# Attention rows loaded by groups of two head pairs, two value products moved behind a branch, and a scratch slot kept longer, in a four-layer kernel on one core

## What was changed

The product rows of q and k are loaded by groups of two pairs instead of halves of four pairs; each transfer is half as large and there are twice as many. Ahead of the branch only group 1 is loaded, and group 2, 3 and 0 behind it. The order of heads in the projected q and k, and the constant matrix of the bound, follow the new grouping. Chunk 1's high and low parts of q and k come in a row ahead of other work. The values of chunks 2 and 3 are computed behind the branch, in bank 7, and VectorE copies both. TensorE branches on `flag` first to the usual path; the general path stands behind it and has a copy of the usual one after it. The repeated small matmuls (`keep_clock`) go. The memory of `x` serves as a slot until the twelfth group, and the asides move to later groups.

```diff
-KEEP = 4
...
-        rows_loaded = [[[sem(f"{m}_rows_loaded{n}_{side}") for side in range(2)] for m in "qk"] for n in range(NCH)]
+
+        rows_loaded = [[[sem(f"{m}_rows_loaded{n}_{g}") for g in range(G)] for m in "qk"] for n in range(2)]
+        rows_loaded += [[[s for s in (sem(f"{m}_rows_loaded{n}_0"), sem(f"{m}_rows_loaded{n}_2")) for _ in range(2)]
+                         for m in "qk"] for n in range(2, NCH)]
...
-        X_BACK = 8
-
-
-        DONE_AT, TAKEN_AT = 8, 9
-        ASIDE = {9: (0, 0), 10: (0, 1), 12: (0, 2), 13: (1, 0), 14: (1, 1), 15: (1, 2)}
+        X_BACK = 12
+
+
+        ASIDE = {(12, 8): (0, 0), (12, 12): (0, 1), (13, 8): (0, 2), (13, 12): (1, 0), (14, 8): (1, 1), (15, 8): (1, 2)}
         ASIDES = 3
-        assert all(ends[k].i >= TAKEN_AT for k in ASIDE)
+        assert all(ends[k].i > i for k, i in ASIDE)
...
-            k = (0, 0, 1, 2)[i % 4]
+            k = (1, 0, 2, 0)[i % 4]
...
-        ROW_LOADS = 16 * PRODUCTS
+        ROW_LOADS = [16 * PRODUCTS * (1 if n < 2 else 2) for n in range(NCH)]
...
-            def product_rows(n, m, side):
+            def product_rows(n, m, g):
                 dst, order = ((qr, (0, 1, 0, 1)), (kr, (0, 0, 1, 1)))[m]
-                wait_zeroed(n, m, (side,))
+                wait_zeroed(n, m, (g // 2,))
                 for i, ready in enumerate((hi_ready, parts_ready)):
                     sp.wait_ge(ready, 2 * n + m + 1)
                     for r in range(PRODUCTS):
                         if order[r] == i:
-                            sp.dma_start(dst[n][PROD_ROW + r:P:STRIDE, PAIRS // 2 * side:PAIRS // 2 * (side + 1), :].bitcast(F32),
-                                         parts[n][m][i][SIDE * side:SIDE * (side + 1), :]).then_inc(rows_loaded[n][m][side], 16)
+                            sp.dma_start(dst[n][PROD_ROW + r:P:STRIDE, 2 * g:2 * (g + 1), :].bitcast(F32),
+                                         parts[n][m][i][P // G * g:P // G * (g + 1), :]).then_inc(rows_loaded[n][m][g], 16)
...
             for n, m in FIRST:
                 constant_rows(n, m)
             for n, m in FIRST:
-                product_rows(n, m, 0)
+                product_rows(n, m, ORDER[0][1])
 
 
             sp.wait_ge(branched, 1)
-            for n, m in FIRST:
-                product_rows(n, m, 1)
+            for g in (2, 3, 0):
+                for n, m in FIRST:
+                    product_rows(n, m, g)
             copy_constants(1, 0, 1, 0)
             copy_constants(1, 2, NCH, 0)
             copy_constants(1, 2, NCH, 1)
             for n, m in ((0, 0), (2, 0), (2, 1)):
                 constant_rows(n, m)
-                for side in range(2):
-                    product_rows(n, m, side)
+                for g in range(G):
...
             for m in range(2):
                 constant_rows(NCH - 1, m)
-                for side in range(2):
-                    product_rows(NCH - 1, m, side)
+                for g in range(G):
+                    product_rows(NCH - 1, m, g)
...
                 take_high(n, 0)
-                if n == 0:
+                if n < 2:
                     take_high(n, 1)
                 if n + 1 < NCH:
                     take_xt(n + 1)
-                if n:
+                if n >= 2:
                     take_high(n, 1)
-                if n % 2 == 0:
+                if n == 0:
...
                     take_values(n)
...
+                if unit.n == 3:
+
+                    act.wait_ge(v_psum, NCH)
...
+            def copy_values(n, bank):
+                return nc.vector.tensor_copy(vaug[:, tiles(n), 0:H * V1].rearrange("p t (h v) -> p t h v", h=H)[:, :, :, 0:HD],
+                                             ps[:, bank, :].rearrange("p (t h v) -> p t h v", t=TPC, h=H))
+
+            def take_values(n, bank):
                 dve.wait_ge(v_psum, n + 1)
-                nc.vector.tensor_copy(vaug[:, tiles(n), 0:H * V1].rearrange("p t (h v) -> p t h v", h=H)[:, :, :, 0:HD],
-                                      ps[:, 2 + n % 2, :].rearrange("p (t h v) -> p t h v", t=TPC, h=H)).then_inc(v_ready[n % 2], 1)
+                copy_values(n, bank).then_inc(v_ready[n % 2], 1)
...
             for s in range(2):
                 low_half(0, s)
             ln1_apply(2)
+            for s in range(2):
+                low_half(1, s)
             bound(1)
-            for n in range(1, NCH):
-                low_half(n, 0)
-                low_half(n, 1)
-                if n == 1:
-                    bound(2)
-                if n % 2:
-                    take_values(n)
+            take_values(1, 3)
+            bound(2)
+            for n in range(2, NCH):
+                for s in range(2):
+                    low_half(n, s)
...
-                if place[unit.c, unit.g] in ASIDE and unit.i == TAKEN_AT:
-                    aside(place[unit.c, unit.g])
-
+                if (place[unit.c, unit.g], unit.i - 1) in ASIDE:
+                    aside(place[unit.c, unit.g], unit.i - 1)
+            for n in range(2, NCH):
+                take_values(n, 7)
             for unit in plan:
...
             def values(n):
-                at_least(pe, v_ready[n % 2], n // 2)
-                natural(2 + n % 2, xt_a[:, cols(n)], W_V).then_inc(v_psum, 1)
+                if n == 3:
+                    pe.wait_ge(v_ready[0], 2)
+                natural(2 + n if n < 2 else 7, xt_a[:, cols(n)], W_V).then_inc(v_psum, 1)
...
                 query_or_key(n, 0)
-                if n:
+                if n == 2:
+                    sum_of_heads()
                     turn_ahead(n)
                 query_or_key(n, 1)
                 if n == 0:
                     fourth_powers()
+                if n < 2:
                     turn_ahead(n)
-                if n == 1:
-                    sum_of_heads()
-                values(n)
-                if n == NCH - 2:
+                    values(n)
+                if n == 2:
                     pe.wait_ge(cb_loaded, 16)
                     pe.wait_ge(flag_ready, 1)
                     small = pe.value_load(flag[0:1, 0:1], min_val=0, max_val=1)
-            keep_clock(KEEP, 0)
-            with pe.If(small == 0):
-                pe.wait_ge(v_ready[0], NCH // 2)
-                pe.wait_ge(v_ready[1], NCH // 2)
+            def general_path():
+                pe.wait_ge(v_ready[0], 1)
+                pe.wait_ge(v_ready[1], 1)
                 pe.wait_ge(parts_ready, 2 * NCH)
                 nc.tensor.matmul(ps[:, 0, 0:2 * P], cb[:, B_ID:B_ID + P], cb[:, 0:2 * P], start=True, stop=True).then_inc(branched, 1)
+                for n in range(2, NCH):
+                    natural(n, xt_a[:, cols(n)], W_V).then_inc(g_values, 1)
...
+            def wait_asides(k, before=TILES):
+                for (group, i), (turned, n) in ASIDE.items():
+                    if group == k and i < before:
+                        pe.wait_ge((y_added, xt_ready[LN2])[turned], n + 1)
+
             def weigh(unit):
                 if unit.i == 0:
 
                     ended = [place[e.c, e.g] for e in ends if e.lane == unit.lane and e.n < unit.n]
                     if ended:
                         pe.wait_ge(ot_ready, 1 + max(ended))
-                    if place[unit.c, unit.g] - 1 in ASIDE:
-                        turn, n = ASIDE[place[unit.c, unit.g] - 1]
-                        pe.wait_ge((y_added, xt_ready[LN2])[turn], n + 1)
+                    if place[unit.c, unit.g] == 1:
+
+                        pe.wait_ge(v_ready[0], 2)
+                        pe.wait_ge(v_ready[1], 2)
+                    wait_asides(place[unit.c, unit.g] - 1)
...
-            pe.wait_ge(v_ready[0], NCH // 2)
-            pe.wait_ge(v_ready[1], NCH // 2)
-            pe.wait_ge(parts_ready, 2 * NCH)
-            nc.tensor.matmul(ps[:, 6, 0:2 * P], cb[:, B_ID:B_ID + P], cb[:, 0:2 * P], start=True, stop=True).then_inc(branched, 1)
-            keep_clock(KEEP, 6)
-            for unit in plan[:2]:
-                for u in range(2):
-                    score(unit, u)
-
-            for unit, ahead in zip_longest(plan, plan[2:]):
-                score(ahead, 0)
-                if unit.n:
-                    weigh(plan[unit.n - 1])
-                score(ahead, 1)
-                aside(unit)
-            weigh(plan[-1])
...
+            def usual_path():
+                rows_seen.clear()
+                pe.wait_ge(v_ready[0], 1)
+                pe.wait_ge(v_ready[1], 1)
+                nc.tensor.matmul(ps[:, 1, 0:2 * P], cb[:, B_ID:B_ID + P], cb[:, 0:2 * P], start=True, stop=True).then_inc(branched, 1)
+                for u in range(2):
+                    score(plan[0], u)
+
+                pe.wait_ge(parts_ready, 2 * NCH)
+                values(2)
+                for u in range(2):
+                    score(plan[1], u)
+                values(3)
+
+                for unit, ahead in zip_longest(plan, plan[2:]):
+                    score(ahead, 0)
+                    if unit.n:
```

(133 more changed lines are left out.)

37 lines of the change are left out of this document (removed).

## The program it belongs to

```python
# x: (1, 2048, 128); H = 16 heads of HD = 8
Q = x @ W_Q.T;  K = x @ W_K.T;  V = x @ W_V.T
attn = Q K^T / sqrt(8) + slope[h] * min(kpos - qpos, 0)    # causal, ALiBi
out = softmax(attn) @ V;  return out @ W_O.T
...
x = x + attn_a(layernorm(x))      # softmax attention, above
x = x + ffn(layernorm(x))         # token shift, relu^2, sigmoid gate
x = x + attn_b(layernorm(x))      # linear attention with rotary features
x = x + ffn(layernorm(x))
```

## The kernel as it stood

| | us |
|---|---|
| median of 3 runs | 338.28 (336.92 to 338.47) |
| the profiled execution's own time | 336.65 |
| its span in the trace | 334.6 |
| TensorE busy | 306.8 (92%) |
| ScalarE busy | 287.3 (86%) |
| VectorE busy | 161.4 (48%) |
| chain that ended last: ScalarE, TensorE, VectorE, issue, DMA | 34%, 31%, 17%, 12%, 3% |
| L527 ScalarE exponentials: busy in `probs`, `parts_last`, `x` | 169.5, 45.0, 20.5 |
| L1126 TensorE scores, busy | 110.7 |
| L1147 TensorE weighted sums, busy in `probs`, `parts_last`, `x` | 98.5, 25.4, 12.1 |

### Its profile

How to read it: one execution, slowest core, us unless ns; L and a number is a source line. 1 busy time by engine, 2 the same in 40 slices (tenths; PEclk the granted TensorE clock), 3 DMA queues, 4 the chain that set the end, 5 groups by cost and what they waited for, 6 DMA issues and landing times.

```text
span 334.6 us, 6057 instructions
## 1 busy us (share of the span) xinstructions
PE 306.8 (92%) x2314; PEld 132.5 (40%) x2314; DVE 161.4 (48%) x425; ACT 287.3 (86%) x411; POOL 57.6 (17%) x56
## 2 busy tenths in 40 slices
PE   3997999999999999999999999999999998979784
PEld 1562223233332323333332322223232467878564
DVE  6851133357545032432533313304613296998976
ACT  8547799998989999999889999998999678863782
POOL 5995000030000000100000100000000042910550
PEclk9996799999999999999999999999999999999999
DMA  7455566832004000000000000000000000000004
GB/s 222 141 150 184 164 187 190 243 123 76 0 2 125 3 0 2 0 2 0 2 1 3 0 2 0 2 0 2 0 3 0 2 0 3 0 2 0 2 1 125
DMA packets 13264, 16.43 MB, mean 49 GB/s; under 512 B 1488, under 2 KB 8016, under 8 KB 13136
## 3 DMA queue, kind: packets, MB, share of 16 engines
q1 hardware_dynamic: 13232, 16.01, 15.8%
HBM read 6.56 MB, written 2.62 MB: 27 GB/s over the span
## 4 chain that ended last, share of the span: by engine, by line
ACT 34%; PE 31%; DVE 17%; issue 12%; DMA 3%; SPq 1%; POOL 1%; ACTq 0%; DVEq 0%
ACT probs L527 23%; PE ps L1147 15%; PE ps L1126 11%; ACT parts_last L527 5%; ACT x L527 4%; PE ps L980 4%; DVE stats L652 3%; DMA kr<-parts_mid 2%; DVE scr L903 2%; DVE scr L892 1%; DMA x<-in_x 1%; ACT scr L536 1%; POOL rstd L422 1%; DVE mv L655 1%; DVE x L878 1%
## 5 line engine op out<-in xcount | busy, mean ns | idle before, releaser
L527 ACT ACTIVATE probs<-ps 128x1024 f32<-128x1024 f32 (+5 forms) x223 | 169.5, 859 | 13.2 <-PE ps L1126 12.1
L1126 PE MATMUL ps<-qr,kr 64*128 64x512 f32 (+6 forms) x592 | 110.7, 427 | 7.9 <-ACT probs L527 4.8
L1126 PEld LDWEIGHTS ps<-qr,kr 64*128 64x128 f32 x592 | 50.0, 187 | 125.8 <-ACT probs L527 85.8
L1147 PE MATMUL ps<-probs,vaug 128*9 128x512 f32 (+5 forms) x892 | 98.5, 499 | 0.4 <-DVE probs L845 0.4
L845 DVE TENSOR_TENSOR probs<-probs,cs 128x512 f32<-128x512 f32 x60 | 41.3, 689 | 99.9 <-ACT probs L527 99.7
L422 POOL TENSOR_TENSOR rstd<-veps,neghalf 128x4 f32<-128x4 f32 x16 | 17.1, 1068 | 222.7 <-DVE veps L658 222.6
L527 ACT ACTIVATE parts_last<-ps 128x1024 f32<-128x1024 f32 (+9 forms) x49 | 45.0, 974 | 1.4 <-PE ps L1126 1.2
L980 PE MATMUL ps<-w,scr 128*128 128x128 f32 x288 | 37.1, 280 | 2.6 <-DVE scr L864 1.1
L980 PEld LDWEIGHTS ps<-w,scr 128*128 128x128 f32 x288 | 34.4, 191 | 7.9 <-DVE scr L864 2.4
L1147 PE MATMUL ps<-parts_last,vaug 128*9 128x512 f32 (+9 forms) x196 | 25.4, 549 | 0.0
L1147 PEld LDWEIGHTS ps<-probs,vaug 128*9 128x9 f32 x892 | 13.6, 88 | 28.2 <-issue 17.1
(11 more groups left out here) (108 smaller groups left out, 238.5 us busy)
## 6 DMA issues: line engine op xcount, KB each, us to landing
x<-in_x SPq DMA_DIRECT2D x8, 256.0 KB, 3.9
qr<-parts_mid SPq DMA_DIRECT2D x16, 128.0 KB, 3.1
kr<-parts_mid SPq DMA_DIRECT2D x16, 128.0 KB, 3.1
kr<-att SPq DMA_DIRECT2D x8, 128.0 KB, 3.1
qr<-att SPq DMA_DIRECT2D x8, 128.0 KB, 3.2
qr<-parts_last SPq DMA_DIRECT2D x8, 128.0 KB, 3.7
kr<-parts_last SPq DMA_DIRECT2D x8, 128.0 KB, 3.2
out_y<-x SPq DMA_DIRECT2D x4, 256.0 KB, 2.3
```

The lines of the kernel that those rows point to most:

```text
L527: nc.scalar.activation(slot[:, 2 * u:2 * u + 2, w0:w1], ps[:, b:b + 2, w0:w1], ACT.Exp).then_inc(exp_done, 1)
L1126: ins = nc.tensor.matmul(ps[:, 2 * (n % 3) + v, w0:w1], kr[kb // TPC][a:a + SIDE, j, P * (kb % TPC):P * (kb % TPC + 1)], qr[unit.c][a:a + ...
L1147: ins = nc.tensor.matmul(ps[32 * v:32 * v + V1, 6 + unit.lane, w0:w1], vaug[:, kb, V1 * h:V1 * (h + 1)], probs_slot(unit)[:, v, w0:w1], st ...
```

## Forecast, written ahead of the run

The prediction took the kernel to be bound by the landing of the first group's last rows. It summed -2.8 + 1 - 1.2 - 1 = -4.0 us to 334.3 us, range 330.8 to 338.2.

## Timing with the edit

Change in run time: -0.78%.

The changed kernel takes 334.62 us (median of 12 runs, 333.30 to 337.99) against 337.50 us of the kernel before, measured beside it (12 runs, 336.64 to 340.48). The ratio is 0.9922 with a 95% interval of 0.9893 to 0.9951: faster by 0.8%, or 2.6 us (1.7 to 3.6). The profiled execution took 333.41 us, with a span of 331.6 us against 334.6.

What follows compares the result with a forecast made beforehand.

Steps and rivals of the forecast that it cites:

- The start: At the first score: half the bytes land sooner (about 2.3 us) and issues end 0.5 us earlier; scores start 2.8 us earlier.
- The other half: Ahead of the first score: the first rows' last four issues follow qr's without a gap, ending at 20.5 us, 0.5 us earlier.
- The values: Between the first scores on TensorE: two value products of 1.05 us each, half counted because ScalarE has work, give back 1 us.
- The clock: Around the first scores: a shorter pause may avoid or shorten the clock's fall, which cost ScalarE 2.4 us; 1.2 us gained.
- The slot, the asides and the branch: Freer x slot and shorter branch gain 1 us; asides cost about the same in later groups, counted 0.
- The doubled number of transfers: Row loads at about 0.65 us each still keep ahead of the groups that use them; counted 0.
- The fear for the other side: Low clock lasts longer, value products stall ScalarE, crowded asides delay VectorE's masks in the last groups: 340.5 us; slower 0.09.
- the queue full: Before the first score: a full queue ahead explained 5.4 us from last issue to use against a 3.1 us median landing.

Runs made afterwards that it cites:

- the late execution: Profiled execution of the changed kernel with the small matmuls put back, four ahead of the branch and four behind it; it took 339.85 us (median 334.93 us).

## Afterwards

### Why the prediction was right in sign and range, and where its sum was off

The main cause of the faster kernel is that the first rows of q and k land earlier because they are moved in half the bytes. The kernel took 337.50 us before and 334.62 us after. With the transfers put back to four pairs, and the order of heads with them, the changed kernel took 342.31 us. With the queue made to wait for the first rows before it issues the next, it took 334.45 us with two pairs and 340.52 us with four. The traces agree: from the last issue of the first rows to the first score it takes 3.0, 4.1 and 4.6 us in the three with two pairs, and 5.2 to 7.5 us in the five with four pairs, the kernel before included. So the smaller transfers bring about 6 us, and the other parts of the change together cost about 3 us: with the wait and transfers of four pairs, the kernel is 0.75% slower than the kernel before (0.41% to 1.08%). Not all of the 6 us is the landing itself: in the traces of the two kernels with the wait the first score differs by 2.9 us, and the granted clock behind it explains much of the rest (1.00 from 22 to 32 us with two pairs, 0.68 with four).

- **The start, foretold 2.8 us earlier: right in size, and in part by luck.** The first score moved from 26.40 to 23.64 us, or 2.76 us. The landing follows the last issue 3.0 us later instead of 5.4 (foretold 3.1); two other traces with the small transfers have 4.1 and 4.6 us. The other half was that the last four issues, started at 17.81 us without a gap, would end at 20.5 us. They ended at 20.64 us, before at 21.01, but they started at 18.20 us, later than before (17.90); they were quicker, 2.44 instead of 3.11 us. In the four other traces with the new order of work these issues end at 20.03, 21.32, 21.50 and 21.82 us, in the two others with the old order at 20.15 and 21.35 us, so this half of the step isn't shown to be a gain. What the step missed is that the landing isn't the same in every execution. Four of 12 executions of the changed kernel had the low clock that all listed ones of the kernel before had, and took 335.7 to 338.0 us. A trace with a low clock, of the changed kernel with the small matmuls put back, shows the first score at 26.08 us, so it had lost nearly all of the lead.
- **The values, 1 us given back: right in size, for another reason.** The step was that two value products between the first scores take TensorE's time, half of it hidden. ScalarE, which works without a pause otherwise in this stretch, is idle for 1.04 us behind the second product. But TensorE isn't short of time there: the second product waits until VectorE has copied the first, and VectorE starts this copy 1.2 us after the product is done, at the end of a pause of 3.32 us around its own branch on `flag`. The move of the values behind the branch put them there. Where that copy came 0.4 us sooner, with the queue made to wait, ScalarE's pause was 0.17 us.
- **The clock, 1.2 us gained: right in direction, and too small.** The prediction read 2.4 us of lost ScalarE time and counted half of it. From the first score to the first group's sums the kernel before takes 19.09 us and the changed one 17.74, or -1.35 us, with the 1.04 us of the values inside. So the clock gave back about 2.4 us, an estimate from these numbers. With the queue made to wait, the stretch took 16.87 us with a pause of 0.17 us, which gives 2.4 us again. The granted clock was 0.76, 0.50 and 0.83 in the windows from 22 to 40 us before and 1.00 in all three after. In the late execution with a shorter fall (0.68, 0.96 and 1.00 in these windows) the same stretch took 19.19 us, 1.45 us more than with the full clock. That the clock stays up because the rows land early is not shown as a rule: with the queue made to wait, TensorE was idle for 2.48 us before its first score and the clock stayed full, and in the kernel before it fell (0.78 from 26 to 28 us) behind a wait of only 1.11 us, which ended at 26.40 us.
- **The slot, the asides and the branch, 1 us gained: wrong.** This is the step that failed. The prediction took the asides to cost the same in later groups and counted 1 us for the freer slot and the shorter branch. The two groups that lost an aside got 0.9 us shorter together, and the two that got a second one 1.5 us longer, so that from the first to the last group's sums 0.5 us was lost. The branch brought nothing that a trace shows, since TensorE is past it at 22.10 us and then waits for the rows until 23.64 us. Made alone in the kernel before, the slot and the asides took 339.56 us, 0.68% more (0.27% to 1.10%), or 2.3 us. The 0.6 us seen in the groups of its trace explain a part. The rest is that five of its 10 executions had a mean clock of 0.978 to 0.980 and took 340.7 to 342.4 us, which only 5 of 49 of the kernel before had. None of these was traced; where their clock falls, and why moved asides should bring that about, is not shown.
- **The doubled number of transfers, counted as nothing: right.** Behind the first score, TensorE, ScalarE and VectorE wait for no transfer in the changed kernel up to 130 us.

In the spans the sum is -2.76 - 1.35 + 0.54 + 0.57 = -3.0 us. (The last term is the store at the end.) Timed it is -2.6 us (-1.7 to -3.6). The -4.0 us of the prediction lie outside that interval. That its 334.3 us came so near to the 334.62 measured is luck: the kernel before measured 337.50 us in the longer comparison, against the 338.28 us started from. The fear for the other side was that without the repeated small matmuls, which the change takes out, the clock stays low, the value products at half speed stall ScalarE, and the crowded asides hold up the last groups. It did not come true through the small matmuls: with them back the changed kernel took 334.93 us, ratio 0.9910 (0.9882 to 0.9937), and three of 13 executions still had the low clock. The stall exists where the clock is low: in the trace of such an execution the first value product takes 2.07 us instead of 1.16, and ScalarE is idle for 1.22 and 0.86 us. The crowded asides cost the 1.5 us named above.

Why a landing can take 5.4 us after the last issue when the median is 3.1 us is seen from the traffic. These are windows of the kernel before, of 2 us each, up to its first score (the last two numbers are DMA share and GB/s):

```profile
19.00:21.00 2.00, 2.00 (x12) 1.36 (x11) 1.11 (x2) 1.49 (x4) 2.00 (x2) 1.00 0.59 170
21.00:23.00 2.00, 2.00 (x10) 1.21 (x9) 0.94 (x2) 1.47 (x3) 2.00 (x1) 1.00 0.62 165
23.00:25.00 2.00, 1.27 (x12) 0.95 (x11) 1.31 (x3) 0.16 (x1) 2.00 (x2) 1.00 0.14 46
```

From 23 to 25 us only 46 GB/s are moved, at a share of 0.14, and yet TensorE waits until 26.40 us. The share is that of about two of the 16 DMA engines (0.14 x 16), so the wait is for a small remainder; which engines have it, and why they are behind, isn't shown. The Trainium skill, "DMA: Bandwidth & Descriptors", section "Why a DMA increments its semaphore by 16 and not by 1", says that a transfer is done only when each engine that has a share in it has finished; this trace fits it, with its 2 us of little traffic ahead of the landing. The prediction called the queue full, which is not what these windows show at the end. Whether rows issued meanwhile also hold the first ones up stays open. With four pairs in the changed kernel, the landing took 7.5 us when the next rows were issued from 22.30 us and 5.2 us when they were held back; but it took 7.2 us too in the kernel before with twelve small matmuls instead of four behind its branch, where they were issued from 24.98 us.

### What to carry to other kernels

When an engine waits for the last of several transfers, compare its wait with the transfers' median time to landing and with the GB/s of the last microseconds: where the traffic has nearly ended and the wait hasn't, cut the bytes that stand ahead of the first use. Then look for the next thing on the chain: here it was a copy by VectorE, moved behind its branch by the same change. List the granted clock of every execution beside its time, as one profile shows only one of several courses. Try an enabling side change, such as moved side work, alone: here it costs 0.68% alone, nearly as much as the whole change brings.

### What the runs showed of the hardware that was not expected

- In the kernel before, twelve small matmuls in a row (1.47 us) just ahead of the wait for the first rows, instead of four, put the fall of the clock off, to beyond 30 us (0.93 from 22 to 32 us, then 0.50), but didn't prevent it, and the time stayed at a ratio of 1.0003.
- In the kernel before, the clock fell between 26 and 28 us (0.78 in that window) although TensorE's single waits around it were short: 0.73 us ahead of the branch's matmul and 1.11 us ahead of the first score. With the queue made to wait, in the changed kernel, a wait of 2.48 us did not bring it down.
- A second, short fall of the clock stands far behind the attention of the first layer in four of the eight kernels traced (for example 0.93 and 0.91 in windows of 20 and 4 us), and each time the tail takes 68.1 us instead of 67.1.
- VectorE stood idle for 3.32 us around its branch on `flag` in the changed kernel, with nothing that the profile shows to end it, and the product that it had to copy was ready for the last 1.2 us of that.
- Transfers of 64 KB served better than those of 128 KB, since half the bytes stood ahead of the first use. The Trainium skill, "DMA: Bandwidth & Descriptors", section "Bandwidth", advises large transfers for the sake of bandwidth. Here the first use waits for the last of a few transfers, and the measurement decides: 334.45 against 340.52 us for the smaller ones, and their median landing is 2.5 us against 3.1.
